# Cross attention and routed FFN: load order, fill rows and the path of the shared output

### What does this kernel compute?

```python
def step(carry, kv_t):                       # _wkv, scanned over the 128 positions
    aa, bb, pp = carry
    kt, vt = kv_t
    ww = u + kt
    q = jnp.maximum(pp, ww)
    e1, e2 = jnp.exp(pp - q), jnp.exp(ww - q)
    y_t = (e1 * aa + e2 * vt) / (e1 * bb + e2)
    ...

x = x + _wkv(..., _layernorm(x), ctx_2048)
xt = _layernorm(x).reshape(-1, 256)          # 2048 tokens
scores = softmax(xt @ Wg.T)                  # 16 experts in 4 groups
...                                          # best 2 groups, then the best 4 experts in them
combine = zeros.at[arange(T)[:, None], topi].add(weights)
h = silu(einsum('td,eid->eti', xt, W1)) * einsum('td,eid->eti', xt, W3)      # inter size 176
y = einsum('etd,te->td', einsum('eti,edi->etd', h, W2), combine)
z = silu(xt @ Ws1.T) * (xt @ Ws3.T) @ Ws2.T  # shared expert, inter size 352
x = x + y + z
```

### Which lines change?

The loads are issued in another order: the weights of chunks 2 and 3 go ahead of the fourth tiles of `x` and `ctx`, and the last chunk and the zero stores go behind them. ScalarE, not VectorE, takes the shared output from `pk[1]`, halves it and writes it to `y_rows`; SyncE stores it, four blocks at a time, as the first content of the even accumulator, which is no longer cleared except for its spare rows. GpSimd waits for these stores before its first scatter, ScalarE before the first expert block. The 16 fills stand behind every second scatter of the first 32, not behind each of the first 16.

```diff
--- before.py
+++ after.py
@@ -224,7 +224,8 @@
             for what in ("xT_ready", "xhi_ready", "h13_ready", "silu_ready", "h_ready", "hT_ready",
                          "hhi_ready", "y_ready"):
                 FF[kind, what] = sem(f"{kind}_{what}")
-        logits_ready, z_added, gated = sem("logits_ready"), sem("z_added"), sem("gated")
+        z_stored = [sem(f"z_stored{i}") for i in range(2)]
+        logits_ready, z_staged, gated = sem("logits_ready"), sem("z_staged"), sem("gated")
 
         vstep = sem("vstep")
         pstep = sem("pstep")
@@ -398,15 +399,18 @@
             load_x(2)
             load_weights(1)
             load_ctx(2)
-            load_x(3)
             load_weights(2)
             load_weights(3)
+            load_x(3)
+            load_ctx(3)
             load_weights(4)
             sp.wait_ge(zero_made, 1)
             sp.dma_start(region[ZR:ZR + P, :], zero[:]).then_inc(acc_cleared, 16)
-            for a in acc_t:
-                sp.dma_start(a, zero[:, 0:C].unsqueeze(1).broadcast_to([P, NB + 1, C])).then_inc(acc_cleared, 16)
-            load_ctx(3)
+            sp.dma_start(acc_t[0][:, NB], zero[:, 0:C]).then_inc(acc_cleared, 16)
+            sp.dma_start(acc_t[1], zero[:, 0:C].unsqueeze(1).broadcast_to([P, NB + 1, C])).then_inc(acc_cleared, 16)
+            for g in range(G):
+                sp.wait_ge(z_staged, GB * (g + 1))
+                sp.dma_start(acc_t[0][:, g * GB:(g + 1) * GB], y_rows[:, g % 2 * GB:(g % 2 + 1) * GB]).then_inc(z_stored[g % 2], 16)
             sp.wait_ge(table_ready, 1)
             for g in range(G - 1):
                 sp.wait_ge(rows_scattered[g], 16 * GB * TOP)
@@ -517,6 +521,8 @@
                                                 rows_x[:, g % 2, b], None).then_inc(rows_scattered[g], 16)
 
             pool.wait_ge(acc_cleared, 48)
+            for i in range(2):
+                pool.wait_ge(z_stored[i], 32)
             pool.wait_ge(fill_ready, 1)
 
             for i in range(BLK):
@@ -527,8 +533,9 @@
                 pool.indirect_dma_start(
                     acc_dram[i % 2], bass.IndirectOffsetOnAxis(ap=row_ids[:, i:i + 1].bitcast(U32), axis=0),
                     y_rows[:, i % YR, :], None, compute_op=ALU.add).then_inc(scattered[i % YR], 16)
-                if i < E:
-                    pool.indirect_dma_start(region, bass.IndirectOffsetOnAxis(ap=fill_rows[:, i:i + 1].bitcast(U32), axis=0),
+                if i % 2 and i < 2 * E:
+                    e = i // 2
+                    pool.indirect_dma_start(region, bass.IndirectOffsetOnAxis(ap=fill_rows[:, e:e + 1].bitcast(U32), axis=0),
                                             zero[:], None).then_inc(filled, 16)
 
         HT = pk[6], pk[3]
@@ -566,6 +573,11 @@
 
                 act.activation(dst, src, (ACT.Exp, ACT.Identity)[l], bias=shift[l][:, b:b + 1], scale=rstd[l][:, b:b + 1]
                                ).then_inc(done, 1)
+
+            def stage_z(t):
+                act.wait_ge(FF["s", "y_ready"], 2 * t + 2)
+                need(act, z_stored[t // GB % 2], 16 * (t // GB // 2))
+                act.activation(y_rows[:, t % (2 * GB)], pk[1][:, 0:C], ACT.Copy, scale=0.5).then_inc(z_staged, 1)
 
             for what, *a in order:
                 s = a[0] if a else None
@@ -607,6 +619,8 @@
                                    ).then_inc(FF["s", "xhi_ready"], 1)
                 elif what == "ffn":
                     n = s
+                    if n >= 6 and n % 2 == 0:
+                        stage_z((n - 6) // 2)
                     if n < UNITS:
                         act.wait_ge(FF["s", "h13_ready"], n + 1)
                         need(act, FF["s", "hT_ready"], n - 3)
@@ -622,10 +636,12 @@
                     need(act, comb_ready, s)
                     act.activation(score[:], masked[:], ACT.Exp).then_inc(scores_exp, 1)
 
+            stage_z(NB - 1)
             act.wait_ge(comb_ready, G)
             act.activation(tmax[:, 0:1], tsum[:, 0:1], ACT.Silu)
 
-            act.wait_ge(FF["s", "y_ready"], UNITS)
+            for i in range(2):
+                act.wait_ge(z_stored[i], 32)
 
             def x_part(i, u):
                 act.wait_ge(FF["r", "xT_ready"], i + 1)
@@ -717,7 +733,7 @@
                     if w >= 0:
                         pe.wait_ge(FF["s", "hhi_ready"], w + 1)
                         if w % 2 == 0:
-                            need(pe, z_added, w // 2)
+                            need(pe, z_staged, w // 2)
                         for c in range(2):
                             m = pe.matmul(pk[1][:, 0:C], h_s[0:IH, w % 2, c], w2_raw[0:IH, w % 2, c],
                                           start=(w % 2 == 0 and c == 0), stop=(w % 2 == 1 and c == 1))
@@ -787,7 +803,7 @@
             def turn(i, u, has, m):
                 n = 0 if m is None else u - LEAD
                 if m is None and i == -1:
-                    pe.wait_ge(z_added, NB)
+                    pe.wait_ge(z_staged, NB)
                 if has(-2):
                     pe.wait_ge(gathered[(u + 2) % GR], 16 * ((i + 2) // GR + 1 if m is None else m + (u + 2) // GR + 1))
                     need(pe, FF["r", "xhi_ready"], i + 1)
@@ -906,12 +922,7 @@
                 if 0 <= u < UNITS:
                     dve.wait_ge(gated, u + 1)
                     dve.tensor_tensor(h[:, u % 4], h[:, u % 4], bank[:, I:2 * I], ALU.mult).then_inc(FF["s", "h_ready"], 1)
-                if n >= 6 and n % 2 == 0:
-                    add_z((n - 6) // 2)
-
-            def add_z(t):
-                dve.wait_ge(FF["s", "y_ready"], 2 * t + 2)
-                dve.scalar_tensor_tensor(base[:, t], pk[1][:, 0:C], 0.5, base[:, t], ALU.mult, ALU.add).then_inc(z_added, 1)
+
 
             def recurrence(what, s):
                 g = s // 2
@@ -1120,7 +1131,6 @@
                 elif what not in ("kt", "key", "now", "xhat", "turn", "logits", "back", "ranks", "rows"):
                     recurrence(what, a[0])
 
-            add_z(NB - 1)
 
 
             taken = []
@@ -1148,7 +1158,6 @@
 
             run_blocks(dve, turn, head)
 
-            dve.wait_ge(z_added, NB)
             for n in range(NB // 2):
                 rows_ = slice(2 * n, 2 * n + 2)
                 dve.wait_ge(acc_loaded[n][0], 16)
```

### What does the profiler show before the change?

The page is one execution under the profiler, slowest core; times in us unless marked ns, Lnnn a source line. Parts: engine busy times, 40 slices in busy tenths (PEclk is TensorE's granted clock), DMA queues, the critical chain, the costliest instruction groups (busy, mean ns, idle before and its releaser), DMA issues.

```text
span 438.6 us, 6409 instructions
## 1 busy us (share of the span) xinstructions
PE 310.7 (71%) x1460; PEld 230.8 (53%) x1461; DVE 198.7 (45%) x593; ACT 160.4 (37%) x461; POOL 222.3 (51%) x217
## 2 busy tenths in 40 slices
PE   0122287029949868789999999999999999994000
PEld 0111264016727645566777777777777777773000
DVE  6479985079999964842212212122121211210045
ACT  1533346004322222124445545455444554542000
POOL 2302221005736727775487886666665666577500
PEclk9999998659968969999999999999999999999555
DMA  7710897901202302373476767666666667645588
GB/s 237 253 45 0 258 323 230 342 6 69 100 37 77 104 26 102 105 217 110 104 142 140 150 130 128 106 114 107 109 114 102 115 105 113 90 54 60 60 271 304
DMA packets 42003, 57.65 MB, mean 131 GB/s; under 512 B 4935, under 2 KB 37831, under 8 KB 41295
## 3 DMA queue, kind: packets, MB, share of 16 engines
q1 hardware_dynamic: 26767, 35.88, 28.1%
q0 software_dynamic: 15216, 21.55, 26.9%
HBM read 29.18 MB, written 28.23 MB: 131 GB/s over the span
## 4 chain that ended last, share of the span: by engine, by line
PE 52%; DVE 24%; issue 7%; SPq 7%; DMA 6%; ACT 2%; POOL 1%; POOLq 0%; DVEq 0%; ACTq 0%
PE bank L668 39%; SPq L408 5%; DVE den L947 5%; PE bank L673 4%; PE bank L662 4%; DMA acc_rows<-y_rows,row_ids 3%; PE bank L722 3%; DMA acc_in<-acc_rows 1%; DVE bb L928 1%; DVE stats L888 1%; DVE h L905 1%; DVE base L914 1%; DVE aa L931 1%; DVE den L938 1%; DVE num L951 1%
## 5 line engine op out<-in xcount | busy, mean ns | idle before, releaser
L527 POOL DMA_INDIRECT acc_rows<-y_rows,row_ids x79 | 123.1, 1558 | 66.2 <-ACT y_rows L652 23.2
L668 PE MATMUL bank<-w_raw,x_r 128*128 x316 | 106.7, 460 | 0.0
L516 POOL DMA_INDIRECT expert_rows<-rows_x,posi x64 | 64.1, 1001 | 61.6 <-DVE posi L1055 43.3
L668 PE MATMUL bank<-w_raw,h_r 88*128 x316 | 81.5, 380 | 0.1
L1145 DVE COPY row_ids<-g_rows 128x1 int32 (+1 forms) x79 | 12.2, 154 | 151.6 <-ACT h L640 151.6
L668 PEld LDWEIGHTS bank<-w_raw,h_r 88*128 88x128 f32 x316 | 59.7, 190 | 20.7 <-issue 0.5
L668 PEld LDWEIGHTS bank<-w_raw,x_r 128*128 128x128 f32 x316 | 53.8, 190 | 17.0 <-issue 0.3
L668 PE MATMUL bank<-w_raw,s_x 128*128 128x352 f32 x128 | 50.9, 526 | 2.1 <-DVE h L908 2.1
L640 ACT ACTIVATE h<-bank 128x176 f32<-128x176 f32 x79 | 25.1, 317 | 61.5 <-PE bank L668 61.5
L646 ACT ACTIVATE h_r<-bank 88x256 f32<-88x256 f32 x79 | 30.0, 380 | 37.3 <-PE bank L673 36.8
L673 PE MATMUL bank<-ident,h 128*88 128x128 f32 x222 | 42.8, 273 | 0.0
(11 more groups left out here) (153 smaller groups left out, 311.9 us busy)
## 6 DMA issues: line engine op xcount, KB each, us to landing
g_rows<-expert_rows SPq DMA_DIRECT2D x79, 136.5 KB, 2.5
acc_rows<-zero SPq DMA_DIRECT2D x2, 2176.0 KB, 36.8
acc_in<-acc_rows SPq DMA_DIRECT2D x16, 256.0 KB, 6.5
w_raw<-in_w_dram SPq DMA_DIRECT2D x3, 1056.0 KB
w_raw<-in_w_dram SPq DMA_DIRECT2D x1, 2112.0 KB
x_in<-in_x_dram SPq DMA_DIRECT2D x4, 512.0 KB, 4.9
v_in<-in_ctx_dram SPq DMA_DIRECT2D x4, 512.0 KB, 7.5
out_dram<-base SPq DMA_DIRECT2D x8, 256.0 KB, 5.5
```

Source lines behind the costliest of these rows:

```text
L516: pool.indirect_dma_start(region, bass.IndirectOffsetOnAxis(ap=posi[:, g, at:at + 1].bitcast(U32), axis=0), rows_x[:, g % 2, b], None).the ...
L527: pool.indirect_dma_start(acc_dram[i % 2], bass.IndirectOffsetOnAxis(ap=row_ids[:, i:i + 1].bitcast(U32), axis=0), y_rows[:, i % YR, :], N ...
L668: m = pe.matmul(out_, left(c), right(c), start=(c == 0), stop=(c == 1))
```

### How long did it take before?

| what | value |
|---|---|
| median of 3 runs | 440.48 us (439.4 to 441.26) |
| the profiled execution | 440.62 us, span 438.6 us |
| busy, share of the span | PE 71%, PEld 53%, DVE 45%, ACT 37%, POOL 51% |
| granted TensorE clock, mean | 0.914 |
| chain that ended last | PE 52%, DVE 24%, issue 7%, SyncE's queue 7%, DMA 6% |
| DMA | 57.65 MB, mean 131 GB/s |

### What did the forecast say?

The prediction took VectorE to bound the first part and TensorE, at 2.49 us per block, the expert part. Its terms summed as 440.5 - 17.6 - 4 - 11 + 5 = 413 us; it predicted 413.5 us, range 408 to 421.

### Faster or slower?

The edit saved 3.6% of the run time.

The kernel after takes 424.11 us (median of 6 runs, 421.74 to 424.63) against 439.94 us (436.89 to 441.35) for the kernel before: ratio 0.9638, 95% interval 0.9598 to 0.9679. That is 15.8 us less. The profiled execution took 422.14 us; its span is 419.9 us against 438.6 us. The two traces are thus 18.7 us apart, 3 us more than the medians: the profiled execution after, at a granted clock of 0.925, is the second fastest of its six, which go from 0.917 to 0.926.

A forecast was written before the change was run, and what follows sets the result against it.

The forecast's parts named there:

- The hole: First part, VectorE's wait before the product needing the fourth context tile: issuing that load earlier closes it, -17.6 us.
- The rival cause: First part: one large zero store less ahead of the context tile closes VectorE's wait, ratio near 0.968; no chance given.
- VectorE freed from the additions: First part: the 16 shared-output additions leave VectorE; those on the chain of waits make 4.4 us, taken as -4 us.
- The hand-over: Shared expert to expert loop: the last shared block's store precedes ScalarE's first staging and delays the first gathers, +5 us.
- The fills: Expert part: a fill behind every second scatter, 5.01 us per pair against TensorE's 4.98, nearly no scatter lateness, -11 us.

### Why the prediction had the direction right and the size wrong

The forecast was 27 us less, 413.5 us; measured are 15.8 us less, 424.11 us. Most of the gain comes from one cause: the load of the fourth context tile no longer stands behind two zero stores of 2176 KB each and 7 MB of weights, all issued only from 45 us on. With that reordering alone the kernel took 0.9579 of the time before (19.1 us less), and the 17.6 us hole of VectorE was gone. Of the other two parts one gives 6 to 8 us and the other takes 7 us.

**The hole, forecast -17.6 us: right.** In the kernel after VectorE goes into that product without a wait, at 70.84 us instead of 89.70 us, and with the load order alone the last shared block ended 17.7 us earlier. The rival cause, that one large zero store less ahead of the tile closes the hole, fell: with the new path of the shared output (ScalarE stages it, SyncE stores it) and the old order 13.6 us of it stayed, and that kernel took 1.0024 of the time before. One reading was off without touching the term: SyncE stood behind the zero stores for 28.8 us (48.49 to 77.28 us), and the 23 us are the piece of it on the chain of waits.

**VectorE freed from the additions, forecast -4 us: wrong, the step that missed in kind.** The prediction took what the additions had on the chain of waits, 4.4 us, as gain. The recurrence did come some 1.4 us earlier with the additions gone (last reciprocal at 124.52 us against 125.91 us, the kernel after against the kernel with the new load order and fills alone). But behind the recurrence TensorE sets the pace, and there the kernels with the new path took 58.9 to 61.1 us to the end of the last shared block, the others 57.9 to 58.0 us. The whole difference lies behind the pause in which TensorE waits for the routing table of the last group. Without an addition of VectorE to wait for (1.0 us before) TensorE comes to it sooner and pauses for 2.8 to 3.0 us instead of 2.0 to 2.1 us. Then the granted clock is 0.50 for 3 to 10 us, where it stayed at 1.00 in the others: a group of four products takes 2.71 us instead of 1.45 us, and from the end of the pause to the end of the last shared block it takes 23.5 to 26.4 us instead of 22.2 us. So on one chip the last shared block ended 1.7 us later than with load order and fills alone, not 4 us earlier (185.62 against 183.93 us). That the longer pause is what lowers the clock is read from eight traces that all agree; no run changed the pause alone.

**The hand-over, forecast +5 us: right in mechanism, too small; 7.2 to 7.6 us.** The store of the last shared blocks has to be issued first, then SyncE loads the row number and issues the first gather. In the kernel after, the last block is staged at 182.28 us, the gather issued at 183.70 us, and TensorE starts on it at 186.60 us after 4.74 us without work. That delays the first product by 5.1 us (6.3 instead of 1.2 us behind the last shared block). That this is the 5 us of the forecast is in part luck: it had 4.9 us for a transfer of 512 KB, while such a store lands in 3.5 us here, and the wait is that of the gather issued behind it. The prediction did not count what follows it: the clock, and with it another 2.3 us until the first expert block is staged. The rows of the kernel after for the wait and for the first products:

```profile
182.30:187.40 5.10, 0.66 (x2) 0.30 (x3) 0.00 (x0) 1.50 (x3) 0.96 (x1) 0.57 0.77 235
187.40:193.50 6.10, 6.07 (x14) 3.56 (x15) 0.54 (x2) 1.34 (x4) 0.00 (x0) 0.52 0.46 122
```

The last group of numbers begins with the granted clock: 0.57 and 0.52, so TensorE works at or near 1.2 GHz until 193.5 us, where it worked at 2.4 GHz (1.00) at this place before. The first product took 2.69 us instead of 1.45 us, the next 2.24 instead of 1.35 us. The Trainium skill, TensorE: Matmul & The Clock Gate, Part 1, says that "the default state is throttled, and activity releases the throttle"; this trace agrees, 0.52 behind the pause against 1.00 without it. With the first eight gathers issued ahead of that store, and ScalarE's wait moved to where it overwrites the rows, the product began 2.4 us after the last shared block, took 1.45 us, and the hand-over shrank from 17.5 to 11.3 us; that kernel took 0.9457 of the time before. So the waits behind the store are the cause, and not the store itself. (The 1.6 us that the prediction gives for this place in the kernel before count from the start of the last addition; from its end it is 1.2 us.)

**The fills, forecast -11 us: the right mechanism, mis-sized; 6.2 us with the fills alone moved, 6.6 us between the kernels before and after.** The lateness of a scatter behind its staged rows, from the timelines, in us:

| block | before | after | difference |
|---|---|---|---|
| 16 | 12.25 | 3.33 | 8.9 |
| 32 | 10.88 | 4.13 | 6.8 |
| 74 | 8.06 | 2.18 | 5.9 |
| 78, the last | 13.55 | 6.91 | 6.6 |

The pace of 5.01 us for a pair held (in most pairs of the first 32 blocks GpSimd's even scatters start 5.02 to 5.04 us apart), and the lateness at block 16 was about what the prediction had (11 us; 16 times 0.65 us are 10.4 us). Three things were overlooked. It took the lateness behind the new order as nearly nothing, but 3.3 us of it stand at block 16. The kernel before does not stay late: behind the fills its scatters run at (413.29 - 263.95) / 62 = 2.41 us, TensorE's blocks at 2.49 us, so 4.2 us are made up by block 74. And the last four blocks are staged only 0.6 to 1.2 us apart, which scatters 2.41 us apart can't follow; that lateness of 4.7 to 5.5 us arises in all eight traces and can't be saved by moving fills. The 13.6 us read at the end, which seemed to confirm that the kernel stays 11 us late, were the fills' share and this share together.

The sum of the traces: -17.7 (load order) - 1.8 (the shared block's lead over the load order alone, 184.03 to 182.28) + 7.4 (hand-over) - 6.6 (scatters) = -18.7 us, which is the difference of the spans. When the same kernel was run again, the 1.8 us lead on the shared block was gone (185.62 us), and its median lay 17.1 us under the kernel before, the first time 15.8 us. The medians without and with the new path, 416.76 and 423.79 us, say the same as the terms: forecast as +1 us net, it costs 7.0 us, 6 us more than forecast; the fills gave 4 to 5 us less than forecast. These two make up nearly all of the 11 us that were missing.

### What carries over to other kernels?

An in-order load queue is to be read by what each wait in it holds back: here a load that had to wait for a buffer stood ahead of 7 MB that waited for nothing, and a load needed next stood behind 4.4 MB of stores needed much later. Work taken from the bound engine counts only as far as that engine bounds; look at the pauses of the other engines, which grew by it here, then follow it to the next hand-over and look for what the new producer makes late there, the prefetches first of all. A lateness read at the end of a pipeline has several shares: take it at several blocks, and subtract what a faster drain of the last blocks causes by itself.

### What did the runs show of the hardware that was not expected?

- A pause of TensorE of 4.7 us cost another 2.3 us behind it: the first product began 5.1 us later than before (6.3 against 1.2 us behind the last shared block), the first staged block came 7.4 us later. In the 6.1 us from 187.40 us on the granted clock was 0.52, and a group of four matmuls took 2.69 us instead of 1.45 us. A pause of 1.4 us, in the kernel with the gathers first, left the clock at 1.00.
- A longer pause went with a lower clock behind it each time: at one and the same place TensorE paused for 2.0 to 2.1 us in four kernels and kept 1.00, and for 2.8 to 3.0 us in four others, where the granted clock then stood at 0.50, in three of them for some 3 us and in one for 10 us. The last is the same kernel as one of the three.
- SyncE's issue of an ordinary load of 512 KB took 27.98 us when about 10 MB had been issued ahead of it from 46.84 us on (the context tile with the new path alone and the old order, issued at 51.63 us); in the kernel before the two zero stores together took 28.79 us to issue at the same place. Such an issue holds up everything that SyncE is to do next. In the kernel after, with the weights of two chunks long landed, each of these issues took about 0.5 us.
